# Perceiver attention layer: scores computed in two orientations, softmax normalised after the value product

## What was changed

Each head's scores are computed twice. First with the queries on partitions, for the maxima only; the maxima of four heads are transposed together, negated, split into a high and a low part, and copied by DMA into two rows under the queries. Then with the keys on partitions: the product runs over the 96 stacked rows, a mask row, and the two rows of maxima, so that it comes out masked and with the maximum taken off. ScalarE takes the exponential, without a bias or sums, in one instruction of 128x1024; ScalarE (three heads of four) or GpSimd (the fourth) writes the high part, GpSimd the low part. The value tile holds columns of ones beside each head's values, so that the product with the values yields the sums of the exponentials in 32 rows. VectorE takes the reciprocal of these (32x256 per head), and multiplies the context of four heads by it. The transposes of the probabilities, their normalisation on GpSimd, and the one-row mask product are gone. There is one buffer for each kind of scores instead of two for one kind. The plan is laid out anew by groups of four heads, and copies inside the arena and the weight loads of the layer are issued from one queue, SyncE's. The normalised latents are written in place.

```diff
 def l1_plan():
-    plan = [("q", 0, 0), ("k", 0, 0), ("v", 0, 0), ("v", 0, 1), ("q", 0, 1), ("s", 0, 0), ("s", 0, 1), ("k", 0, 1)]
-    for u in range(UNITS):
-        for h in range(G1):
-            nu, nh = u + (h + 2) // G1, (h + 2) % G1
-            if nu < UNITS:
-                plan.append(("s", nu, nh))
-            plan += [("t", u, 2 * h), ("t", u, 2 * h + 1)]
-            if u or h:
-                plan.append(("c", u, h - 1) if h else ("c", u - 1, G1 - 1))
-            if u:
-                plan += {0: [("v", u, 0), ("v", u, 1)], 1: [("x", u - 1, 1)], 4: [("o", u - 1, 0)],
-                         5: [("o", u - 1, 1)]}.get(h, [])
-            if h == 6:
-                plan.append(("x", u, 0))
-            if u < UNITS - 1 and h in (2, 3, 6, 7):
-                plan.append(("qk"[h in (3, 7)], u + 1, h // 4))
+
+
+
+
+    groups = UNITS * 2
+
+    def follow(g, kind):
+        return [(kind, g // 2, g % 2)] if g < groups else []
+
+    def score(g, f):
+        return [("s", g // 2, g % 2 * 4 + f)] if g < groups else []
+
+    plan = [("q", 0, 0), ("k", 0, 0), ("v", 0, 0), ("y", 0, 0), ("v", 0, 1), ("y", 0, 1), ("s", 0, 0), ("q", 0, 1),
+            ("s", 0, 1), ("k", 0, 1), ("s", 0, 2), ("s", 0, 3), ("m", 0, 0)]
+    for g in range(groups):
+        u, i = divmod(g, 2)
+        h, last = 4 * i, g == groups - 1
+        plan += [("e", u, h)]
+        if g:
+            plan += [("c", u, 3) if i else ("c", u - 1, 7)]
+        if u and not i:
+            plan += [("y", u, 0), ("y", u, 1), ("x", u - 1, 1)]
+        if last:
+            plan += [("e", u, h + 1), ("o", u - 1, i), ("x", u, 0), ("c", u, h), ("e", u, h + 2)] + TAIL[:2] + [
+                ("c", u, h + 1), ("e", u, h + 3)] + TAIL[2:] + [("c", u, h + 2)]
+            continue
+        plan += [("e", u, h + 1)]
+        if u < UNITS - 1:
+            plan += [("v", u + 1, i)]
+        plan += score(g + 1, 0) + [("c", u, h)]
+        plan += [("e", u, h + 2)] + score(g + 1, 1) + [("c", u, h + 1)] + score(g + 1, 2)
+        if u:
+            plan += [("o", u - 1, i)]
+        if i:
+            plan += [("x", u, 0)]
+        plan += [("e", u, h + 3)] + score(g + 1, 3) + follow(g + 2, "q") + follow(g + 1, "m") + follow(g + 2, "k")
+        plan += [("c", u, h + 2)]
     u = UNITS - 1
-    return plan + [("c", u, G1 - 1)] + each("L", 0) + [("x", u, 1), ("o", u, 0), ("o", u, 1)]
-
-
+    return plan + [("c", u, 7), ("x", u, 1), ("o", u, 0), ("o", u, 1)]
...
+        rcp = gel[:, 1, :].rearrange("p (s n) -> p s n", s=2)
+        cpart = sb("cpart", [P, 2, SEQ])
+        nml = sb("nml", [P, 2, 4, 2])
+        mrow = sb("mrow", [8, 2, P], F32R)
...
+                    if kind == "k":
+                        half, of = divmod(u % HB, 2)
+                        row = MASK_ROWS[half]
+                        sp.wait_ge(hi_done, s.job((kind, u, i)) + 1)
+                        sp.wait_ge(mask_done, 2 * (s.h + 1))
+                        alone(sp)
+                        sp.dma_start(f32(lq[i][QH2, :, :]), f32(lq[i][QH, :, :])).then_inc(stack_done, 16)
+                        sp.dma_start(f32(lk[i][KH2, :, :]), f32(lk[i][KH, :, :])).then_inc(stack_done, 16)
+                        sp.dma_start(f32(lk[i][MASK_AT:MASK_AT + 1, :, 0:SEQ]),
+                                     cpart[row:row + 1, of, :].unsqueeze(1).broadcast_to([1, 4, SEQ])).then_inc(stack_done, 16)
+                    if kind == "m":
+                        sp.wait_ge(ring_free, s.job((kind, u, i)) + 5)
+                        alone(sp)
+                        for z in range(2):
+                            at = MASK_AT + 1 + z
+                            sp.dma_start(f32(lq[i][at:at + 1, :, :]).rearrange("p f (q n) -> p (f q) n", n=P),
+                                         f32(mrow[:, z, :])).then_inc(rows_done, 16)
...
+                g.memset(f32(lvt[:, :, :].rearrange("p t (e n) -> p (t e) n", n=160)[:, :, 64:96]), 1.0).then_inc(init_done, 1)
...
+                    if kind == "e":
+                        at = head % 2
+                        if i % 4 == 3:
+                            pool.wait_ge(e_done, head + 1)
+                            g.tensor_scalar(lpt[0][:, at, :, :], p1[:, at, :, :], 1.0, 1.0, ALU.mult,
+                                            ALU.mult).then_inc(ph_pool, 1)
+                        pool.wait_ge(*p_hi_done(head))
+                        g.tensor_tensor(lpt[1][:, at, :, :], p1[:, at, :, :], f32(lpt[0][:, at, :, :]),
+                                        ALU.subtract).then_inc(pl_done, 1)
...
+                    if kind == "e":
+                        at = head % 2
+                        act.wait_ge(st_full, head + 1)
+                        if head >= 2:
+                            act.wait_ge(pl_done, head - 1)
+                        a_.activation(p1[:, at, :, :], S[1][:, :, :].rearrange("p a (b n) -> p (a b) n", n=SEQ),
+                                      ACT.Exp, scale=SCALE1).then_inc(e_done, 1)
+                        if i % 4 < 3:
+                            act.wait_ge(e_done, head + 1)
+                            a_.activation(lpt[0][:, at, :, :], p1[:, at, :, :], ACT.Copy).then_inc(ph_act, 1)
...
+                    if kind == "m":
+                        act.wait_ge(rows_done, 32 * group)
+                        act.wait_ge(ring_full, s.job(e) + 1)
+                        a_.activation(mrow[:, 0, :], ring[s.bank(e)][0:8, 0:P], ACT.Copy,
+                                      scale=-1.0).then_inc(hi_done, 1 + s.outputs_after(e))
...
-                    if kind == "t":
-                        hd, half = divmod(i, 2)
-                        if half == 0 and (u, hd) != (UNITS - 1, G1 - 1):
-                            exps_of(u * G1 + hd + 1)
-                        hi_of(s, None, e, lpt[0][:, hd % 2, half, :])
                     if kind == "c":
                         n = s.n + u // HB
-                        hi_of(s, None, e, cpart[:, i % 2, :], src=ring[s.bank(e)][32:64, 0:SEQ])
+                        k = u * G1 + i
+                        if k >= 2:
+                            act.wait_ge(ring_free, s.job(("c", (k - 2) // G1, (k - 2) % G1)) + 5)
+                        row = 32 if i % 2 == 0 else 64
+                        hi_of(s, None, e, cpart[0:32, i % 2, :], src=ring[s.bank(e)][row:row + 32, 0:SEQ])
...
             def l1(s):
-                def recip_of(head):
-                    recip(s.score(head), head % 4)
-
                 ln = s.h * LN_HALF + 6
                 for kind, u, i in L1_PLAN:
                     e = (kind, u, i)
+                    head = (s.h * UNITS + u) * G1 + i
+                    group = s.h * 2 * UNITS + 2 * u + i
                     if kind == "s":
-                        head = u * G1 + i
-                        nmax(s.score(head), head % 4, head % 2, KEYS1, SCALE1)
-                        if head == 1:
-                            recip_of(0)
-                    if kind in "sx":
+                        dve.wait_ge(top_full, head + 1)
+                        v_.tensor_reduce(nml[:, i // 4, i % 4, :], S[0][:, :, :], AX.X, ALU.max).then_inc(top_done, 1)
+                    if kind == "x":
+                        dve.wait_ge(ring_free, s.job(("c", u, 4 * i + 3)) + 5)
+                        v_.tensor_tensor(csum[:, i, :], csum[:, i, :], rcp[:, i, :], ALU.mult).then_inc(sum_done, 1)
...
-                    if kind == "t":
-                        hd, half = divmod(i, 2)
-                        if half == 0 and (u, hd) != (UNITS - 1, G1 - 1):
-                            recip_of(u * G1 + hd + 1)
-                        lo_of(s, None, e, lpt[0][:, hd % 2, half, :], lpt[1][:, hd % 2, half, :])
...
+                    if kind == "m":
+                        dve.wait_ge(hi_done, s.job(e) + 1)
+                        v_.scalar_tensor_tensor(out=mrow[:, 1, :], in0=bank[0:8, 0:P], scalar=-1.0, in1=f32(mrow[:, 0, :]),
+                                                op0=ALU.mult, op1=ALU.subtract).then_inc(ring_free, 1)
                     if kind == "c":
                         if i % 4 == 0:
                             dve.wait_ge(cl_done, s.h * 2 * UNITS + 2 * u + i // 4 - 2 + 3)
+                        r, top, sums = 32 * (i % 4), 32 * (i % 2), 64 - 64 * (i % 2)
+                        dve.wait_ge(ring_full, s.job(e) + 1)
+                        v_.reciprocal(rcp[r:r + 32, i // 4, :], bank[sums:sums + 32, 0:SEQ])
                         dve.wait_ge(hi_done, s.job(e) + 1)
-                        r = 32 * (i % 4)
-                        v_.tensor_tensor(csum[r:r + 32, i // 4, :], bank[0:32, 0:SEQ], cpart[:, i % 2, :],
+                        v_.tensor_tensor(csum[r:r + 32, i // 4, :], bank[top:top + 32, 0:SEQ], cpart[0:32, i % 2, :],
                                          ALU.add).then_inc(ring_free, 1)
...
                     if kind == "s":
+                        g = i // 4
                         if i % 4 == 0:
```

(158 more changed lines are left out.)

140 lines of the change are left out of this document (74 added, 66 removed).

## The computation

```python
# B=8, 256 latents and 256 context rows each, 512 features, 16 heads of DH=32, all float32
h = jnp.concatenate([x, latents], axis=1)            # 512 keys
q = (latents @ q_w + q_b).reshape(b, k_len, NH, DH)
kv = (h @ kv_w + kv_b).reshape(b, p + k_len, NH, DH, 2)
kmat, v = (kv[..., 0], kv[..., 1])
attn = jnp.einsum('bkhd,bnhd->bhkn', q, kmat) / DH
attn = jnp.where(full_mask[:, None, None, :], attn, -jnp.inf)
attn = jax.nn.softmax(attn.astype(jnp.float32), axis=-1)
attn_out = jnp.einsum('bhkn,bnhd->bkhd', attn, v).reshape(b, k_len, H)
attn_out = attn_out @ out_w + out_b + residual
out = rmsnorm(attn_out, postnorm_w)
```

## Baseline

| what | value |
|---|---|
| median of three runs | 3545.01 us |
| profiled execution, its own time | 3543.95 us |
| its span | 3542.1 us |
| TensorE matmul busy, share of the span | 3417.3 us, 96% |
| VectorE busy | 2056.3 us, 58% |
| ScalarE busy | 1708.3 us, 48% |
| GpSimd busy | 1365.9 us, 39% |
| 1400 to 1450 us (inside `l1`): TensorE, VectorE, ScalarE, GpSimd busy | 48.02, 40.00, 37.41, 20.37 us |
| 1580 to 1590 us (end of `l1`): TensorE, VectorE, ScalarE, GpSimd busy | 4.08, 6.87, 3.46, 4.41 us |
| copy of the key rows inside the arena by DMA, 128 KB, from issue to landing | 2.2 us |
| scaling of the maxima, 128x2, VectorE, mean of one | 173 ns |

### One profiled run, no edit

One profiled execution on the slowest core, in us unless ns is written; L12 is line 12 of the kernel. 1 busy time (PEld: TensorE's weight loads), 2 busy tenths in 40 slices (PEclk: granted clock), 3 DMA queues, 4 the chain that ended last, 5 costly groups with the idle time before them and its releaser, 6 DMA issues.

```text
span 3542.1 us, 56011 instructions
## 1 busy us (share of the span) xinstructions
PE 3417.3 (96%) x19904; PEld 2934.4 (83%) x19904; DVE 2056.3 (58%) x3568; ACT 1708.3 (48%) x3681; POOL 1365.9 (39%) x1454
## 2 busy tenths in 40 slices
PE   7999999999999999989999999999999999999899
PEld 6888888888878778777878888888888787877777
DVE  5555566555562478874265555665555625788732
ACT  3444444444443477763344444444444335777632
POOL 5333344434342344353153434344343423444421
PEclk9999999999999999999999999999999999999999
DMA  3111111101011211112220101111111112011111
GB/s 106 50 39 42 35 45 37 48 27 54 27 44 58 69 28 40 24 33 83 77 76 28 53 27 46 34 37 48 33 48 33 42 55 78 18 40 25 43 60 39
DMA packets 65823, 161.59 MB, mean 46 GB/s; under 512 B 21456, under 2 KB 21456, under 8 KB 64656
## 3 DMA queue, kind: packets, MB, share of 16 engines
q1 hardware_dynamic: 59136, 135.77, 12.0%
q0 software_dynamic: 6544, 23.91, 2.6%
HBM read 138.68 MB, written 8.39 MB: 42 GB/s over the span
## 4 chain that ended last, share of the span: by engine, by line
PE 82%; DVE 10%; ACT 3%; POOL 3%; issue 2%; ACTq 0%; DVEq 0%; POOLq 0%
PE ring L1318 68%; PE ring L1338 6%; PE scores L1318 4%; PE ring L1590 3%; DVE arena L1242 3%; DVE nms L953 2%; DVE nm L951 2%; PE scores L1571 1%; PE scores L1573 1%; POOL hT_lo L473 1%; ACT probs L684 1%; POOL probs L489 1%; DVE res L947 1%; POOL arena L473 1%; DVE arena L918 1%
## 5 line engine op out<-in xcount | busy, mean ns | idle before, releaser
L1318 PE MATMUL ring<-w_hi,arena 128*128 128x512 f32 x2176 | 738.7, 399 | 29.1 <-POOL arena L613 13.6
L456 POOL TENSOR_TENSOR w_lo<-w_raw,w_hi 128x1024 fp32r<-128x1024 f32 (+1 forms) x224 | 507.6, 2269 | 357.2 <-ACT w_hi L662 357.2
L489 POOL TENSOR_SCALAR probs<-probs,rc 128x256 f32<-128x256 f32 (+1 forms) x768 | 413.3, 554 | 402.6 <-DVE rc L957 402.1
L473 POOL TENSOR_TENSOR arena<-tmp,arena 128x512 fp32r<-128x512 f32 x160 | 210.7, 1317 | 892.2 <-ACT arena L679 892.2
L684 ACT ACTIVATE probs<-scores,nms 128x257 f32<-128x257 f32 (+1 forms) x768 | 412.2, 542 | 257.2 <-DVE nms L953 252.0
L1318 PEld LDWEIGHTS ring<-w_hi,arena 128*128 128x128 f32 x2176 | 413.1, 190 | 119.5 <-issue 16.6
L1318 PE MATMUL ring<-hT_hi,w_hi 128*128 128x512 f32 (+1 forms) x1280 | 474.2, 370 | 7.2 <-POOL hT_lo L473 3.4
L1318 PE MATMUL ring<-hT_lo,w_hi 128*128 128x512 f32 (+1 forms) x1280 | 471.7, 369 | 0.0
L1318 PE MATMUL ring<-hT_hi,w_lo 128*128 128x512 f32 (+1 forms) x1280 | 471.5, 368 | 0.0
L1318 PE MATMUL ring<-w_lo,arena 128*128 128x512 f32 x1088 | 430.7, 396 | 0.0
L947 DVE TENSOR_TENSOR res<-ring,res 128x512 f32<-128x512 f32 x416 | 285.2, 686 | 232.2 <-PE ring L1318 225.7
(11 more groups left out here) (95 smaller groups left out, 6543.0 us busy)
## 6 DMA issues: line engine op xcount, KB each, us to landing
w_raw<-wsets SPq DMA_DIRECT2D x208, 512.0 KB, 3.5
vr_raw<-vrows SPq DMA_DIRECT2D x52, 256.0 KB, 3.7
arena<-arena POOLq DMA_DIRECT2D x32, 256.0 KB, 3.1
res<-x SPq DMA_DIRECT2D x16, 256.0 KB, 3.7
latents<-res POOLq DMA_DIRECT2D x4, 1024.0 KB, 4.8
arena<-arena POOLq DMA_DIRECT2D x32, 128.0 KB, 2.2
res<-latents POOLq DMA_DIRECT2D x4, 1024.0 KB, 6.7
out<-res SPq DMA_DIRECT2D x16, 256.0 KB, 2.0
```

What stands on the lines that cost most here:

```text
L456: ins = g.tensor_tensor(W[1][:, lo:lo + width], w_raw[:, lo:lo + width], f32(W[0][:, lo:lo + width]), ALU.subtract)
L473: g.tensor_tensor(dst_lo, src, f32(dst_hi), ALU.subtract).then_inc(tmp_done, 1)
L489: ins = g.tensor_scalar(dst[:, q, :], dst[:, q, :], rc[:, j, q:q + 1], 1.0, ALU.mult, ALU.mult)
L1318: ins = t_.matmul(dst, lhs[a], rhs[b], start=(k == 0), stop=(k == n - 1))
```

## Timing with the edit

The kernel now needs 2.0% more time.

The changed kernel takes 3616.48 us (median of 4 runs, 3613.02 to 3618.68) against 3545.68 us for the kernel before, measured beside it: ratio 1.0197, 95% interval 1.018 to 1.0215. It is 71 us slower. The forecast was 3510 us, faster.

A forecast was written before the change was run, and what follows sets the result against it. TensorE was taken to set the pace at 39.2 us per unit, with VectorE level at 38 us; 4 to 5 us of waits made 43.7 us, 2.2 us less than before, times 16 is 35 us: 3510 us, range 3430 to 3578.

The forecast's parts named there:

- TensorE's work falls: Perceiver layer, per head: mask-row score products (1.37 us) and transposes (0.84 us) go, 1.38 us of products come, 0.83 us less.
- The price of the reciprocal: VectorE, one 32x256 reciprocal per head: at least 0.412 us, taken as four additions, 1.7 us, an assumption.
- TensorE sets the pace: Perceiver layer before the change: TensorE, busy 48.0 of 50 us, was taken to pace each 45.85 us unit.
- 4 to 5 us per unit for imperfect packing: Perceiver layer: added for level TensorE and VectorE, single score buffers and the maxima's path, giving 43.7 us per unit.
- the VectorE sum: VectorE per unit of eight heads: 36.7 us falls to 23.2 us, then new work and reciprocals bring it to 38 us.
- the small new work: VectorE in the Perceiver layer: about 1.3 us of small work gained, besides the reciprocals.
- If the reciprocal is cheap, the time comes close to 3430 us: Whole kernel, favourable case: a cheap reciprocal on VectorE brings the time close to 3430 us, the range's lower end.
- The row copy of the maxima: Every four heads, a DMA copy of maxima ahead of the next scores; part of the 4 to 5 us per unit.
- The stated way to the other side: VectorE: reciprocal 2.5 us or more per head, 45 us per unit before waits, unit about 48, kernel 3575 us; slower 0.31.

## Afterwards

### Why the prediction was wrong

**What the change cost.** The change made the kernel 71 us slower, 3616.5 against 3545.7 us, because of the new reciprocal: with a copy of the same shape in its place the kernel took 3544.9 us against 3547.9 us before, ratio 0.9992 (0.9983 to 1.0002). The 128 reciprocals of 32x256 take 1.75 us each, a copy 0.42 us; of the 171 us between them 72 us showed. A variant that computes the same result with one reciprocal of 128x256 for four heads, also 1.75 us, took 3573.1 us. In the stretch from 1300 to 1500 us the reciprocal is 20.1% of the chain that ended last.

**TensorE's work falls: right in direction, sized badly.** The forecast was 0.83 us less per head, 106 us in all. TensorE's busy time over the kernel fell by 88.5 us, from 3417.3 to 3328.8 us. The two added 512-wide score products, taken as 0.39 us each, really follow each other so that both need 0.46 us, the next work starting at 1418.20 us after 1417.74 us:

```profile
1417.74 0.62 PE L1689 MATMUL scores<-arena 97*128 97x512 f32 x2
1418.20 1.09 PE L1715 MATMUL ring<-arena 128*96 128x256 f32 x8
```

Durations of single pipelined matmuls were added where distances between starts were wanted. By this term 0.3 us more per head went than was forecast. Busy time shows less than the forecast, but it moves with more than the work: with copies for the reciprocals, and all matmuls as in the changed kernel, it fell by 114 us. So the size of the saving stays uncertain between these figures, and it did not turn the sign.

**The price of the reciprocal: right.** The prediction assumed four additions of its shape, 1.7 us; it takes 1.75 us. Its slope is (1751 - 159) / 254 = 6.3 ns per column, from the reciprocals of 256 and of 2 columns, where the maximum over 1024 columns takes 1.2 ns per column. The Trainium skill ("VectorE: DVE Perf Modes", section "First, the fixed hardware budget") says that the reciprocal is an iterative divide that repeats eight times. The trace agrees that each column costs several plain ones, with 6.3 against 1.2 ns, about five rather than eight.

**"TensorE sets the pace": too simple, and the first step that failed.** It was read from 48 of 50 us busy. The kernel before, with its mask products left out, had 0.90 us less TensorE work per head, 115 us, and gained 42 us; TensorE's busy share in the layer fell from 96 to 85%, beside VectorE's 85%, and its wait for VectorE's evacuations grew from 5.2 to 17.3 us of 200. So the other engines were close behind already before the change. Time taken from the fullest one was worth about a third of its length.

**"4 to 5 us per unit for imperfect packing": the step that decided.** The forecast put VectorE at 38 us per unit of eight heads and the unit at 43.7 us, 2.2 us less than before. VectorE is busy for 171.2 of 200 us, 40.9 us of a unit of 47.8 us, and the unit before took 45.5 us in the same stretch. So the VectorE sum was 3 us too small, and about 7 us of waiting stand on top of it. Of the 3 us, 0.4 us are the reciprocals and 0.9 us the small new work (2.2 us per unit, taken as 1.3 us). TensorE is idle for 9.4 us of a unit, where it was 1.8 us before, and its largest wait is for VectorE's maxima, 14.7 us of 200; with copies for the reciprocals it is 3.4 us. VectorE works in a fixed order between steps of the other engines, and at 86% busy it held them up. Over the kernel the forecast gave the units 35 us back. If all 32 groups of four heads lost what the eleven steady ones of their half did, 1.14 and 0.88 us each, they lost 32 us. By this estimate this step accounts for about 67 of the 106 us between forecast and result.

**No term for the start and the end of the layer: the third step that failed.** It accounts for the other 39 us or so. In the first half, taking the eleven steady groups as measured and all the rest of the layer as start and end, the changed kernel lost 40.6 us, which splits into four parts with the help of the kernel that copies instead of taking reciprocals:

| first half, us against the kernel before | eleven steady groups | start and end |
|---|---|---|
| all of the change but the reciprocals | -14.5 | +16.7 |
| the reciprocals | +27.0 | +11.4 |

With cheap reciprocals the steady rhythm is better than before, 21.43 against 22.75 us for four heads, but the start and the end of the layer eat it, and the first MLP activation after the layer comes at 1602.34 us, against 1600.12 us. In the changed kernel the way from the second to the third group takes 35.8 us (23.8 before), and the way behind the last evacuation of keys 66.1 us (54.0 before). A likely reason, argued from the order of work and not tested at these places, is that fewer steps run side by side there while the chain from maxima through transposes, evacuation, row copy, exponential, high part and GpSimd's low part is longer. GpSimd's 2.39 us for the low part of 128x1024 is a link of that chain: cut to a quarter, with cheap reciprocals, the kernel took 3501.4 us, another 43 us less. This gain came in the steady rhythm too (20.63 us for four heads), and a VectorE multiplication became 0.4 us shorter per group by the same edit.

**"If the reciprocal is cheap, the time comes close to 3430 us": wrong.** With copies it was 3544.9 us. The figure also lies below the 3440 us that the prediction's own TensorE sum allowed.

**The row copy of the maxima: not it.** Left out, with its waits, the kernel took 3620.6 us; TensorE then waited for the exponential of the head before, 18.5 us in place of 16.5 us for both.

**The stated way to the other side** had a reciprocal of 2.5 us and a unit of about 48 us. The unit of 47.8 us came, with a reciprocal of 1.75 us: the mechanism, VectorE taking over the pace, was named, but its threshold was set where VectorE's sum alone, 45 us, nearly fills the old unit. It acts well before, when the sum is 40.9 us, 86% of the new unit. That the unit agrees is luck: the price was wrong, and more waiting made up for it.

**Open.** The granted clock in the stretch is 0.91, against 1.00 before and 0.96 with the copies: a mix of the two levels, 1.2 and 2.4 GHz, on an engine idle for 20, 4 and 16% of the time. No run holds the clock fixed, so how much of the 72 us came through it isn't known. An estimate of its size: the mean clocks of the whole profiles, 0.965, 0.974 and 0.987 over 3613.7, 3540.3 and 3542.1 us, leave 126, 92 and 46 us of full clock missing in the changed kernel, with the copies and before. If missing clock costs time alike in all three, at most some 34 of the 72 us went through it. Between the kernel before and the one with copies there are 46 us of it, so the lower clock stays a rival for the gain that cheap reciprocals did not bring. Without the row copy the rhythm was even slower, 24.51 us, and the mean clock of the kernel 0.956, the lowest of all.

### To carry to other kernels

When the busiest engine is relieved by moving work to one that is already at 80%, don't compare pure sums: in this kernel an engine busy for 86% of the stretch held the others up, and about 40% of what was taken from the engine in front (37% for TensorE before the change, 42% for VectorE after it) reached the end. A reciprocal of a row vector broadcast over 32 partitions took the same 1.75 us here as one over 128, so gather first, and take one. Give the start and the end of a stage a term of their own: a deeper chain per head pays there even where its steady rhythm is better.

### What was not expected of the hardware

- The reciprocal takes 1751 ns for 32x256 from PSUM and 1748 ns for 128x256 from SBUF: four times the partitions added nothing. The two were not changed one at a time.
- A VectorE multiplication of 128x256 with both inputs in SBUF took 1088 ns with the full low part on GpSimd and 682 ns with a quarter of it (both with copies for the reciprocals).
- Two products of one row (256 columns) between the two score products of a head cost 0.90 us together: 1.37 us with them, 0.47 us without, though 256-wide products of full height start 0.12 us apart. Weight loads of TensorE around them in the kernel before (start, duration, idle before):

```profile
1401.53 0.19 PEld L1571 LDWEIGHTS scores<-arena 96*128 96x128 f32 x1
1401.96 0.18 PEld L1573 LDWEIGHTS scores<-arena,ones 1*128 1x128 f32 x1 [0.24 <-issue]
1402.27 0.19 PEld L1571 LDWEIGHTS scores<-arena 96*128 96x128 f32 x1
1402.69 0.18 PEld L1573 LDWEIGHTS scores<-arena,ones 1*128 1x128 f32 x1 [0.24 <-issue]
```

The loads for the one-row products start 0.42 us after the load before, with 0.24 us of idle time for which the profile shows no wait. Without them the two score loads form one run of 0.31 us. The reason was not tested.
